# Moving the first norm of each batch from VectorE to GpSimd

**Profile.** The page is one execution under the profiler, slowest core; times in us unless marked ns, Lnnn a source line. Parts: engine busy times, 40 slices in busy tenths (PEclk is TensorE's granted clock), DMA queues, the critical chain, the costliest instruction groups (busy, mean ns, idle before and its releaser), DMA issues.

```text
span 2815.3 us, 68314 instructions
## 1 busy us (share of the span) xinstructions
PE 2714.2 (96%) x22048; PEld 2315.1 (82%) x22048; DVE 1882.9 (67%) x6924; ACT 1537.5 (55%) x3845; POOL 1236.7 (44%) x1440
## 2 busy tenths in 40 slices
PE   7999999999999999899999999999999999999997
PEld 6777777777777777688888888888888888888886
DVE  6999999999999998566444445555555555555552
ACT  4788888888888888343333333333333333333332
POOL 2444444444444444000000016666666666666663
PEclk9999999999999999899999999999999999999998
DMA  3222222222222222422322224444444444444432
GB/s 97 76 79 76 82 79 78 79 80 79 76 81 79 78 78 67 140 90 94 105 93 89 89 83 106 84 84 84 84 83 85 83 84 83 83 83 84 83 65 34
DMA packets 226673, 234.95 MB, mean 83 GB/s; under 512 B 26481, under 2 KB 205426, under 8 KB 226418
## 3 DMA queue, kind: packets, MB, share of 16 engines
q1 hardware_dynamic: 173170, 165.49, 18.4%
q0 software_dynamic: 49152, 67.14, 14.5%
q10 hardware_dynamic: 4224, 0.52, 0.1%
HBM read 130.31 MB, written 102.76 MB: 83 GB/s over the span
## 4 chain that ended last, share of the span: by engine, by line
PE 59%; POOL 0%; issue 0%; DMA 0%; DVE 0%; ACT 0%; DVEq 0%; ACTq 0%; POOLq 0%
PE y_ps L944 19%; PE g_ps L927 19%; PE u_ps L927 19%; PE x_ps L912 2%; POOL out L870 0%; DMA inp<-normed_rows_transposed 0%; DVE xlo L1135 0%; ACT xhi L980 0%; DVE hlo L1156 0%; DVE h L1149 0%; ACT hhi L1009 0%; ACT g L1003 0%; DVE yo L1170 0%; ACT yo L996 0%; DVEq L696 0%
## 5 line engine op out<-in xcount | busy, mean ns | idle before, releaser
L518 ACT ACTIVATE pr<-sc,nmax 128x128 f32<-128x128 f32 x2048 | 651.2, 396 | 0.0
L870 POOL DMA_INDIRECT out<-yo,idx x256 | 416.5, 1627 | 305.3 <-DVE yo L1170 221.6
L854 POOL DMA_INDIRECT inp<-normed_rows,idx x256 | 284.4, 1111 | 445.6 <-DVE xlo L1135 331.6
L1003 ACT ACTIVATE g<-g_ps 128x512 f32<-128x512 f32 x384 | 229.0, 596 | 452.2 <-PE u_ps L927 452.1
L598 DVE CUSTOM_DVE_ANT_0 sc<-s_ps,nbias 128x128 f32<-128x128 f32 x2048 | 460.6, 285 | 21.7 <-issue 12.2
L1156 DVE TENSOR_TENSOR hlo<-h,hhi 128x512 fp32r<-128x512 f32 x384 | 266.8, 695 | 272.5 <-ACT hhi L1009 272.5
L1009 ACT ACTIVATE hhi<-h 128x512 fp32r<-128x512 f32 x384 | 242.7, 632 | 364.1 <-DVE h L1149 364.1
L944 PE MATMUL y_ps<-whi,hhi 128*128 128x256 f32 x1536 | 427.8, 279 | 2.8 <-DVE hlo L1156 2.8
L944 PE MATMUL y_ps<-whi,hlo 128*128 128x256 f32 x1536 | 427.6, 278 | 0.0
L944 PE MATMUL y_ps<-wlo,hhi 128*128 128x256 f32 x1536 | 427.5, 278 | 0.0
L1149 DVE TENSOR_TENSOR h<-u_ps,g 128x512 f32<-128x512 f32 x384 | 264.6, 689 | 215.3 <-ACT g L1003 214.9
(11 more groups left out here) (105 smaller groups left out, 4828.1 us busy)
## 6 DMA issues: line engine op xcount, KB each, us to landing
xt<-in_x SPq DMA_DIRECT2D x128, 128.0 KB, 2.0
ct<-in_ctx SPq DMA_DIRECT2D x128, 128.0 KB, 2.1
x_rows<-x SPq DMA_DIRECT2D x128, 128.0 KB, 1.7
normed_rows<-x SPq DMA_DIRECT2D x128, 128.0 KB, 1.7
normed_rows_transposed<-x2T SPq DMA_DIRECT2D x128, 128.0 KB, 1.7
inp<-normed_rows_transposed SPq DMA_DIRECT2D x32, 512.0 KB, 5.3
res<-x_rows SPq DMA_DIRECT2D x32, 512.0 KB, 4.7
out<-yo SPq DMA_DIRECT2D x32, 512.0 KB, 3.3
```

Of the source, the lines that this page charges most:

```text
L518: act.activation(pr[s % 2][:, g, j, :], sc[s % 2][:, g, j, :], ACT.Exp, bias=nmax[s % 2][:, g, j:j + 1], scale=-1.0).then_inc(exp_done[g], 1)
L854: pool.indirect_dma_start(out=inp[q % 2][:, r, :], out_offset=None, in_=xn_rows, in_offset=bass.IndirectOffsetOnAxis(ap=idx_e[es][:, q * R ...
L870: pool.indirect_dma_start(out=out_rows, in_=yo[q % 2][:, r, :], in_offset=None, out_offset=bass.IndirectOffsetOnAxis(ap=idx_e[es][:, q * R ...
L1003: act.activation(act_g[f % 2][:, :], g_ps[f % 2][:, :], ACT.Gelu).then_inc(gelu_done, 1)
```

**Timings so far.**

- Time, median of 3 runs: 2810.51 us (2808.17 to 2813.86)
- The profiled execution: own time, span: 2817.05 us, 2815.3 us
- 700 to 1080 us, attention: PE, DVE, ACT, POOL busy: 366.14, 352.11, 320.83, 184.75 us of 380
- 1200 to 1500 us, feed-forward: PE, DVE, ACT, POOL busy: 300.00, 171.02, 108.21, 0.20 us of 300
- Granted TensorE clock in both stretches: 1.00
- The first norm on VectorE (L573), 600 to 1000 us: 47 times, 411 ns each
- The second norm on GpSimd (L309), same stretch: 47 times, 1227 ns each

**Reference program.**

```python
def _layernorm(x, axis=-1, eps=1e-05):
    m = jnp.mean(x, axis=axis, keepdims=True)
    v = jnp.var(x, axis=axis, keepdims=True)
    return (x - m) / jnp.sqrt(v + eps)

# x, ctx: 128 batches x 128 tokens x 256 columns, float32
x = x + cross_attention(_layernorm(x), ctx, ctx, Wq, bq, Wk, bk, Wv, bv, rel_emb)   # 16 heads of 16
x = x + moe_ffn(_layernorm(x), gate_w, Wg, Wu, Wd, Ws_g, Ws_u, Ws_d)                # 16 experts, one shared
```

**Change tried.**

`norm_in` leaves VectorE's round and enters GpSimd's, between the inverse root of batch `b + 4` and `keep_residual` of batch `b + 3`. It works on the same batch, `b + 3`, in the round of the same number. The statistics of a batch now wait until the norm that reads the same `mv1` buffer is done.

```diff
@@ gpsimd
+            def norm_in(b, s):
+                ready, used = count(pool, b + 1), count(pool, b - 1)
+                pool.wait_ge(const_pool, 1)
+                pool.wait_ge(rstd1, ready)
+                wait(pool, t_done, used)
+                pool.tensor_scalar(xn[s % 2][:, :], xt[s % 4][:, :], mv1[s % 2][:, 0:1], rs1[s % 2][:, 0:1],
+                                   ALU.subtract, ALU.mult).then_inc(xn_done, 1)
...
                 if live(b + 4):
                     inverse_root(b + 4, s + 4, stats1, mv1, rs1, eps1, rstd1)
                 if live(b + 3):
+                    norm_in(b + 3, s + 3)
                     keep_residual(b + 3, s + 3)
@@ vector
             def stats_in(b, s):
                 dve.wait_ge(x_ld[s % 4], 16 * rounds(b, s, 4))
+                wait(dve, xn_done, b - 1)
                 stats(xt[s % 4], b, s, st1, mv1, var1, stats1)
-
-            def norm_in(b, s):
-                dve.wait_ge(rstd1, b + 1)
-                wait(dve, t_done, b - 1)
-                dve.tensor_scalar(xn[s % 2][:, :], xt[s % 4][:, :], mv1[s % 2][:, 0:1], rs1[s % 2][:, 0:1],
-                                  ALU.subtract, ALU.mult).then_inc(xn_done, 1)
...
-                if live(b + 3):
-                    norm_in(b + 3, s + 3)
```

**Estimate beforehand.** The loop from att over TensorE's transposes, scores and projections to qk and att sets the round; the moved norm joins it, 9.86 us against 8.41. Times 128 that is 186 us, less some 10: 2986 us, range 2950 to 3015.

**Effect.** Slower: a run takes 6.0% more time than it did.

| | before | after |
|---|---|---|
| Time, median of 5 runs each | 2813.78 us (2808.17 to 2815.59) | 2981.60 us (2979.90 to 2985.89) |
| Ratio to before, 95% interval | | 1.0604 (1.0590 to 1.0617) |
| The profiled execution: own time, span | 2817.05, 2815.3 us | 2985.89, 2983.6 us |
| Start of the first and of the last of the 128 `att` steps | 49.4, 1127.9 us | 58.9, 1298.8 us |
| From the last `att` step to the end of the span | 1687.4 us | 1684.8 us |

The kernel takes 168 us longer, a median against a median. In the profiled executions the last `att` step comes 170.9 us later: 161.4 us of that lie between the first and the last of these steps (1239.9 against 1078.5 us) and 9.5 us ahead of the first. The feed-forward phase is unchanged within 3 us. So the whole loss lies in the attention rounds, with a little in their start.

A forecast was written before the change was run, and what follows sets the result against it.

The forecast's parts named there:

- Taking the norm off VectorE brings nothing: Attention round, VectorE: 0.34 us less work looks like 44 us won, but VectorE would mostly wait for the projections; counted as nothing.
- The norm ends 3.61 us after the attention output, and the transposes start 1.45 us later: GpSimd to TensorE: xn ready at about 806.39, so the transposes start at about 806.45 in place of 805.00.
- The new loop is 9.86 us: Attention round: att to xn, hand-over, transposes to projections' end, hand-over, qk to att's end; 9.86 us against 8.41.
- Times 128 that is 186 us, less about 10 us: All attention rounds: the longer loop costs 186 us, less some 10 for small TensorE waits the later start may swallow.
- GpSimd's load and the later second norm harm nobody: GpSimd's round: load grows to about 5.2 us, not full; later keep_residual and second norm still end ahead of their readers.
- The strongest way to the other side: GpSimd's xn arrives before TensorE wants it, VectorE's 0.34 us is won in full: 2767 us; faster by over 0.2%: 3%.

**Why the prediction was right.**

The prediction was 2986 us (2950 to 3015), slower; the kernel took 2981.60 us against 2813.78, a ratio of 1.0604 (1.0590 to 1.0617).

**The main cause.** The norm's result is needed by TensorE shortly after the point at which GpSimd's round can begin. GpSimd starts a round with the residual, which waits for VectorE's attention output of that round, then waits for the statistics of the next batch, and does the moved norm only behind both: it ended 3.59 us after the attention output, and TensorE, in order, stood 1.36 us for it in each round. The loop attention output, norm, transposes, projections, `qk`, attention output grew from 8.41 to 9.84 us. With the same instruction moved to the head of GpSimd's round, ahead of the residual, the kernel took 2804.94 us against 2815.00 for the kernel before on the same chip: the wait, and the 168 us with it, are gone.

**Point by point.**

- *Taking the norm off VectorE brings nothing, since `qk` needs the projections, which end just then.* Right on the loop, and slightly too strict. With the norm left out of the kernel before (the queries then come from unnormalised rows) it took 2804.33 us against 2815.00, a gain of about 10 us where 128 x 0.34 = 44 were at stake. In the profiled executions 6.5 us lie ahead of the first attention output, 2.7 us in the rounds. In the usual round VectorE then waits for the projections instead. The three rounds in which it also prepares weights are bound by VectorE, and took 9.8 in place of 10.1 us.
- *The norm ends 3.61 us after the attention output, and the transposes start 1.45 us later.* Measured 3.59 us, and a wait of 1.36 us.
- *The new loop is 9.86 us: 3.61 + 0.06 + 4.27 + 0.03 + 1.89.* Measured 3.59 + 0.06 + 4.26 + 0.04 + 1.89 = 9.84 us.
- *Times 128 that is 186 us, less about 10 us that small waits of TensorE inside the 4.27 us would swallow.* The size was near, the place wrong. The 4.27 us did not shrink. What is swallowed is in every fourth round, in which TensorE makes the router logits: it took 8.73 us before and 9.83 after, so it lost 1.1 us and not 1.4, as its own extra 0.3 us now hides in the wait for the norm. The three rounds with the weights lost nothing (10.1 us before, 9.95 to 10.12 after), and the last four have no first norm to wait for. In sum the rounds lost 161.4 us. Against that the start, for which the sum had no term, lost 9.5 us. The rounds thus lost some 25 us less than the 186, not 10, and the start gave part of it back. That the total came so near the forecast is in part luck.
- *GpSimd's load and the later second norm harm nobody.* With an unread norm of the same shape added to GpSimd at the same place, and VectorE's norm kept, the kernel took 2812.34 us, a ratio of 0.9996 (0.9986 to 1.0005). GpSimd was busy for 5.4 us of a round after the change (207.01 of 380 us), where the forecast had 5.2.
- *The strongest way to the other side: TensorE's round trails GpSimd's by one more than read, 2767 us.* It did not happen. The distance is what the written order of the rounds says: TensorE asks for the norm of batch b + 3 next to the start of round b + 1, and GpSimd makes it in round b behind that round's residual. Even without that wait the 2767 us were out of reach, as the first point shows.

The forecast rested on one question: what the moved instruction now stands behind, and when its reader next wants the result. The busy shares point the other way (VectorE 93% and GpSimd 49% busy in the rounds before), and so does the fact that VectorE had hardly any waits.

GpSimd's 1.22 us for a norm that takes VectorE 0.41 was in the sum, but as a length on that loop only. GPSIMD Engine Reference of the Trainium skill (Engine selection) puts elementwise work on VectorE and calls GpSimd about 2 times slower for operations of two inputs and roughly at line rate for those of one. The measurement differs: this instruction, of one tile and two scalars per partition, was 3.0 times slower (1.22 against 0.41 us). Yet with the norm at the head of its round this slower engine did it at no cost, so here the place decides and not the rate.

**What to carry to other kernels.**

Before work is moved to an engine with time to spare, write down what the first instruction of that engine's round waits for, what else stands ahead of the moved one, and when the reader of its result needs it: an engine can be idle for 3.6 us of a round and still be late. If the inputs of the moved work are ready a round earlier, put it ahead of the first wait. And an engine without waits is not yet the bound: see whether what it waits for next would be ready sooner.

**What the runs showed of the hardware that was not expected.**

With the norm one more instruction back on GpSimd, behind the addition of the value bias to the input, the kernel took 3111.57 us in its one execution, 130 us above the changed kernel. TensorE's waits for the norm grew from 1.36 to 2.04 us, and its granted clock no longer held. In 21 of the 127 rounds it stood at 0.50 to 0.55 (0.50 is the 1.2 GHz level) for 3 us behind such a wait, and such a round took 12.1 to 12.2 us against 10.51 (one, in which VectorE also prepares weights, 12.71). In sum this was 35 us. In the other rounds of that kernel, with waits of 1.75 to 2.04 us where they were read, the granted clock was 1.00 in that stretch, and no run shows what picks the 21. With waits of 1.36 us it was 1.00 from 100 to 1290 us. TensorE: Matmul & The Clock Gate of the Trainium skill (HAM oscillation — how this bites in real kernels) describes TensorE falling back to the slow clock again and again in a loop in which it waits for its data; the 21 rounds agree with that. So a longer wait of TensorE in a loop can cost more than its own length.
